# A norm guard moved to GpSimd, table work moved to the heads of the steps, zero matmuls left out, and tensors placed elsewhere

## The chip, the cores and the metric

The kernel runs on one core of one Trainium2 chip. The metric is the device time of one execution in microseconds; the median of 3 runs before the change is 4547.81 us (4546.17 to 4555.53). Differences of about 0.2% can be told from no change.

## What is computed

The input x has 8 images of 256 channels and 128 x 128 pixels. The first of two layers dominates. It normalises x by groups, projects it to 512 channels (8 heads of 32 point channels and 32 value channels), and cuts each image into four quarters (regions) of 64 x 64 pixels. In each region and head it forms 64 centres as block means. Each pixel is given to the centre with the largest cosine similarity, and the weighted values are summed by centre and spread back:

```python
nx = x_point / jnp.maximum(jnp.linalg.norm(x_point, axis=2, keepdims=True), 1e-12)
nc = c_point / jnp.maximum(jnp.linalg.norm(c_point, axis=2, keepdims=True), 1e-12)
sim = jax.nn.sigmoid(alpha * jnp.einsum('mlc,msc->mls', nx, nc) + beta)
max_v, max_i = sim.max(axis=2), sim.argmax(axis=2)
agg = cat_c.at[idx].add(mv[:, None] * cat_x)
agg = agg[:, :-1] / agg[:, -1:]
disp = mv[:, None] * agg[idx]
out = jnp.einsum('nchw,dc->ndhw', disp, Wm) + bm[None, :, None, None]
```

The result is added to x. The second layer normalises again by groups and multiplies each channel by a gate, which comes from channel statistics through two small matrices.

## The kernel before, in words

The pixels are worked in 512 groups of 256 pixels (4 rows of a region's 64 columns); 16 groups make a region, 64 an image. One loop of 543 steps runs on every engine, each with its own program order, and semaphores tie them together. In step i several groups are in work at once, at different ages. G0 = i is split into high and low parts (xh on ScalarE, line 936; xl on GpSimd, line 774). G1 = i - 1 is projected: yh, ysq on ScalarE (lines 918, 922), yl on VectorE (line 1130), and TensorE turns the squares (line 1365) so that VectorE can sum them to norms (norm, line 1147). G2 = i - 2 is compared with the centres, and its largest similarities, one-hot choices and weighted values are made (VectorE lines 1076, 1083, 1090, 1117, 1123). G3 = i - 3 is added to the region's sums on TensorE (line 1334). Groups 20 to 22 steps old get their averages back: TensorE gathers them (line 1319), ScalarE copies the spread similarities to mvx (line 904), VectorE multiplies (line 1143), ScalarE and GpSimd split the product (dh line 897, dl line 723), TensorE mixes it (a part of line 1187), VectorE adds it to x (line 1135).

All exact products of float32 are three matmuls of high and low parts, recorded at line 1187 in the helper `three`. In a step TensorE does, in this order: similarities (moving ch, cl), the projection of points (moving xh, xl), of values (moving wph, wpl), the mixing (moving dh, dl), the gather (line 1319), the sums (1334), the spread of similarities (1355), the turning of squares (1365). The value matmuls write PSUM bank 3, which the spread similarities of line 1355 also use, so they wait on s_mx until mvx has been copied. The projection of points shares bank 0 with the turned squares and waits on s_nc.

The guard is line 1150, at the end of VectorE's norm work: VectorE waits for its own reduction and writes rnorm, the norms' squares with a lower bound. ScalarE takes the logarithm (lnn, line 983) and the exponential (line 986), which gives the inverse norm, at the end of its step. At the head of its next step stand dh and mvx. VectorE's zarg (line 1083) needs the exponential.

GpSimd's order in a step is: dl (line 723, waits for dh), the second remainder of the values (line 727), every second step a band of the previous image scaled (fin, line 737), jobs that come once an image (pooled_blocks line 575, image_sums, gate_input, normalised, squared_centres and others), xl, in two steps of an image weights_low (line 551), and last the first remainder of the values (line 784, waits for line 1334 among others).

At each region's end, sums become a table of averages. In step 19 + 16 R ScalarE copies the sums out of PSUM (hold_totals, line 863), between the squares ysq and xh; GpSimd's table_mean (lines 634 to 644 and the first table part) starts behind line 727; VectorE inverts the counts (line 1113). In step 20 + 16 R GpSimd does table_rest (lines 624, 628) behind line 727, and TensorE's gather of that step needs it. Once a region, TensorE also opens the region's sums with a matmul of zeros that clears their PSUM bank (line 1327), and closes them with another (line 1339).

SBUF tensors are placed in the order of their declarations, one behind the other.

Of the kernel before, what the change touches and what calls it, by code (L numbers as in the profile page):

```python
# [12 lines left out]
P = 128  # L13
# [27 lines left out]
def cluster_block(nc, x, wp_t, bp_col, bv_diag, wm_t, bm_col, alpha, beta, w1_t, w2_t, first_centre, out):  # L41
# [64 lines left out]
    with ctx:  # L106
# [30 lines left out]
        ez = sb("ez", [P, 2, TILES * HEADS])  # L137
        zero = sb("zero", [P, 1, P], BF16)

        mvp = sb("mvp", [P, 2, P], BF16)  # L140
        mvt = sb("mvt", [P, PAIRS, P], BF16)
        sel = sb("sel", [P, 2, TILES, HEADS, CH], BF16)
        mvx = sb("mvx", [P, M * PX])
        dsq = sb("dsq", [P, M, PX])

        ws = sb("ws", [P, K, 2 * C])
        wph = sb("wph", [P, K, 2 * C], F32R)
# [4 lines left out]
        cl = sb("cl", [P, 2, M, HPM * CENTRES], F32R)  # L152
        tab = sb("tab", [P, 2, 3, KT, 2, CH], BF16)
        aggf = sb("aggf", [P, KT, CH])
        den = sb("den", [P, KT, 1])
# [359 lines left out]
        def _(pool):  # L515
# [199 lines left out]
            for i in range(STEPS):  # L715
                G0, G2, G3, JD = i, i - 2, i - 3, i - GATHER - 1
                if on(JD):
# [7 lines left out]
                if on(G3):  # L725
                    pool.wait_ge(s_r1, upto(G3))
                    pool.tensor_tensor(vals[:, REST2], vals[:, REST1], vtop[:, REST1],  # L727
                                       ALU.subtract).then_inc(s_v3, 1)
                R = (i - 20) // GROUPS
                if (i - 20) % GROUPS == 0 and 0 <= R < 4 * N:  # L730
                    table_rest(R)
                for n, b in scale_at(i):
# [46 lines left out]
                if on(G2):  # L779
                    pool.wait_ge(s_vs, upto(G2))  # L780
                    pool.wait_ge(s_vm, upto(G2))
                    pool.wait_ge(s_agg, upto(G2 - 1))
                    pool.wait_ge(s_mp, upto(G2 - 1))
                    pool.tensor_tensor(vals[:, REST1], vals[:, whole(G2)], vtop[:, whole(G2)],  # L784
                                       ALU.subtract).then_inc(s_r1, 1)


        @block.scalar
        def _(act):
# [96 lines left out]
            for i in range(STEPS):  # L886
# [11 lines left out]
                if on(JX):  # L898
                    act.wait_ge(s_ex, upto(JX))
                    act.wait_ge(s_d, upto(before(JX)))  # L900
                    if JX == late + 1:
                        act.wait_ge(s_agg, upto(NG - 1))
                    spread, _, _, _, _, x_bank = weighted_set(JX)
                    nc.scalar.activation(spread, x_bank[:, :], ACT.Copy).then_inc(s_mx, 1)  # L904
                for n, c in units_at(i - 1):
                    square_chunk(n, c)
# [17 lines left out]
                if i % PER == 0 and PER <= i < NG:  # L924
                    weights_high(i // PER, 0)
                R = (i - 19) // GROUPS
                if (i - 19) % GROUPS == 0 and 0 <= R < 4 * N:
                    hold_totals(R)
                if i % PER == 1 and PER < i < NG:
# [77 lines left out]
        def _(dve):  # L1007
# [3 lines left out]
            V.memset(tab[:, :, :, :, :, :], 0.0)  # L1011
            V.memset(zero[:, :, :], 0.0)
            V.memset(ones[:, :], 1.0)
# [51 lines left out]
            for i in range(STEPS):  # L1065
# [12 lines left out]
                if on(G2):  # L1078
                    dve.wait_ge(s_rk, upto(G2))
                    dve.wait_ge(s_rn, upto(G2))  # L1080
                    if (i - 20) % GROUPS == 0 and i >= 20:
                        dve.wait_ge(s_tread, upto((i - 20) // GROUPS))
                    V.tensor_tensor(zarg[:, G2 % 2], rank[:, :, :].rearrange("p t h -> p (t h)"), r_ps[G2 % 2],
                                    ALU.mult).then_inc(s_z, 1)
# [60 lines left out]
                if on(G1):  # L1145
                    dve.wait_ge(s_n2, upto(G1))
                    V.tensor_reduce(norm2[:, :], n_ps[:, :].rearrange("p (a c) -> p a c", c=CH), axis=AX.X,  # L1147
                                    op=ALU.add).then_inc(s_n2s, 1)
                    dve.wait_ge(s_n2s, upto(G1))
                    V.tensor_scalar(rnorm[:, :], norm2[:, :], NORM2_MIN, None, ALU.max).then_inc(s_nc, 1)  # L1150
                if on(J3) and J3 % GROUPS == GROUPS - 1:
# [27 lines left out]
        def _(pe):  # L1179
# [69 lines left out]
            for i in range(STEPS):  # L1249
# [23 lines left out]
                if on(G1):  # L1273
                    b = G1 % 2
                    pe.wait_ge(s_xl, upto(G1))
                    pe.wait_ge(s_nc, upto(G1 - 1))
                    if G1 % PER == 0:
# [45 lines left out]
                if on(G3):  # L1323
                    pe.wait_ge(s_z, upto(min(G3 + 1, NG - 1)))
                    if G3 % GROUPS == 0:
                        pe.wait_ge(s_tread, upto(G3 // GROUPS - 1))
                        mm(a_ps, zero[:, 0], zero[:, :, 0:AGG].broadcast_to([P, KT, AGG]), start=True, stop=False,
                           skip_group_check=True)
                    pe.wait_ge(s_v3, upto(G3))
                    for t in range(TILES):  # L1330
                        for kt in range(KT):
                            for j in range(2):
# [3 lines left out]
                                        vtop[:, parts(G3), t, h, :],  # L1336
                                        start=False, stop=False, skip_group_check=True)
                    if G3 % GROUPS == GROUPS - 1:
                        op = mm(a_ps, zero[:, 0], zero[:, :, 0:AGG].broadcast_to([P, KT, AGG]), start=False,
                                stop=True, skip_group_check=True)  # L1340
                    op.then_inc(s_agg, 1)
# [64 lines left out]
```

## Time and profile before

| | |
|---|---|
| median of 3 runs | 4547.81 us |
| lowest to highest | 4546.17 to 4555.53 us |
| the profiled execution: time | 4553.8 us |
| the profiled execution: span from first to last instruction | 4552.0 us |
| TensorE's mean granted clock | 0.981 of full speed |
| busy time of ScalarE and GpSimd | 2714.6 us, 3103.7 us |

The profile is of one execution. The span is its time from the first to the last instruction; 1.8 us lie around it. PE is TensorE, DVE is VectorE, ACT is ScalarE, POOL is GpSimd. A busy engine has work recorded; matmuls overlap in TensorE's pipeline, so starts of matmuls tell more than their ends. The idle time in front of an instruction is put down to the one that released it.

### The profile page before, as it was taken

The numbers are of one execution on the slowest core, as the hardware profiler recorded it, in microseconds if no ns is written. First come the engines' busy times: TensorE is split into PE (matmuls) and PEld (weight loads), VectorE is DVE, ScalarE is ACT, GpSimd is POOL, SyncE is SP. The second block draws the span as 40 slices with busy tenths as digits, with TensorE's granted clock in tenths as the row PEclk, the third lists the DMA queues.
The fourth block names the chain that finished last, engine by engine and source line by source line (L and its number), as shares of the span: only waits on it lengthen the run. The fifth ranks groups of instructions, "written<-read, shape, count | busy, mean of one in ns | idle before, by whom it ended". The sixth has DMA issues, their size and how long they took to land.

```text
span 4552.0 us, 131916 instructions
## 1 busy us (share of the span) xinstructions
PE 4150.9 (91%) x45648; PEld 3907.1 (86%) x45648; DVE 3975.9 (87%) x8406; ACT 2714.6 (60%) x8331; POOL 3103.7 (68%) x3525
## 2 busy tenths in 40 slices
PE   2788999999999999999999999999999999999982
PEld 1788889998899988899999898999888999989981
DVE  5887899998999989998999989999899988888872
ACT  5655566666666666666666666666666665555542
POOL 2455666677777777777777767777777777777762
PEclk9999999999999999999999999999999999999996
DMA  5554455587888978989999878888789986667668
GB/s 186 126 126 118 122 129 138 148 199 176 194 199 197 192 182 192 197 195 191 191 195 197 197 180 192 200 200 199 176 191 200 196 182 156 163 156 165 157 154 266
DMA packets 1865906, 810.31 MB, mean 178 GB/s; under 512 B 1670288, under 2 KB 1670688, under 8 KB 1865248
## 3 DMA queue, kind: packets, MB, share of 16 engines
q1 hardware_dynamic: 1865248, 801.86, 76.5%
q8 instruction: 373, 6.11, 0.6%
q14 instruction: 285, 2.33, 0.2%
HBM read 398.82 MB, written 260.05 MB: 145 GB/s over the span
## 4 chain that ended last, share of the span: by engine, by line
PE 67%; issue 7%; POOL 7%; DVE 6%; POOLq 4%; SPq 3%; DMA 3%; ACT 3%; ACTq 0%; DVEq 0%
PE bank L1187 47%; PE bank L1319 7%; PE bank L1365 5%; PE bank L1334 3%; PE bank L1355 2%; POOL vals L727 2%; DVE norm L1147 2%; POOLq L622 2%; POOL vals L784 1%; DVE rnorm L1150 1%; POOL dl L723 1%; DMA chunk<-x 1%; DMA out<-fin 1%; SPq L414 1%; POOL tab L624 1%
## 5 line engine op out<-in xcount | busy, mean ns | idle before, releaser
L723 POOL TENSOR_TENSOR dl<-dsq,dh 128x512 fp32r<-128x512 f32 x503 | 649.5, 1291 | 694.0 <-ACT dh L897 694.0
L983 ACT ACTIVATE lnn<-rnorm 128x16 f32<-128x16 f32 x512 | 110.8, 216 | 1466.8 <-DVE rnorm L1150 1466.8
L774 POOL TENSOR_TENSOR xl<-xr,xh 128x512 fp32r<-128x512 f32 x512 | 656.2, 1282 | 359.0 <-ACT xh L936 348.0
L1076 DVE TENSOR_REDUCE rank<-bank 128x8 f32<-128x512 f32 x1024 | 654.0, 677 | 15.4 <-PE bank L1187 14.8
L1090 DVE TENSOR_TENSOR hot<-bank,rank 128x512 bf16<-128x512 f32 x1024 | 656.4, 683 | 1.3 <-issue 1.3
L1187 PE MATMUL bank<-xh,wph 128*128 128x256 f32 x2048 | 587.5, 287 | 54.0 <-DVE rnorm L1150 38.7
L1187 PE MATMUL bank<-ch,yh 128*128 128x256 f32 x2048 | 629.2, 307 | 0.0
L1187 PE MATMUL bank<-wph,xh 128*128 128x256 f32 x2048 | 605.2, 295 | 6.0 <-ACT mvx L904 4.9
L784 POOL TENSOR_TENSOR vals<-vals 128x528 f32<-128x528 f32 x512 | 547.5, 1069 | 58.6 <-PE bank L1334 21.3
L1187 PE MATMUL bank<-cl,yh 128*128 128x256 f32 x2048 | 580.6, 283 | 0.0
L1187 PE MATMUL bank<-ch,yl 128*128 128x256 f32 x2048 | 579.7, 283 | 0.0
L1187 PE MATMUL bank<-dh,wmh 128*128 128x256 f32 x2012 | 563.3, 280 | 13.0 <-POOL dl L723 12.8
L1187 PE MATMUL bank<-xl,wph 128*128 128x256 f32 x2048 | 573.5, 280 | 0.0
L1187 PE MATMUL bank<-wpl,xh 128*128 128x256 f32 x2048 | 573.3, 280 | 0.0
L1187 PE MATMUL bank<-wph,xl 128*128 128x256 f32 x2048 | 573.1, 280 | 0.0
L1187 PE MATMUL bank<-xh,wpl 128*128 128x256 f32 x2048 | 572.8, 280 | 0.0
L1187 PE MATMUL bank<-dh,wml 128*128 128x256 f32 x2012 | 560.4, 279 | 0.0
L1187 PE MATMUL bank<-dl,wmh 128*128 128x256 f32 x2012 | 560.3, 278 | 0.0
L727 POOL TENSOR_TENSOR vals<-vals 128x528 f32<-128x528 f32 x512 | 548.2, 1071 | 1.4
L1147 DVE TENSOR_REDUCE norm<-bank 128x16 f32<-128x512 f32 x512 | 353.2, 690 | 169.6 <-PE bank L1365 169.1
L1319 PE MATMUL bank<-hot_t,tab 128*64 128x256 bf16 x6144 | 434.9, 277 | 45.1 <-POOL tab L624 45.1
L1130 DVE SCALAR_TENSOR_TENSOR yl<-bank,bpf,yh 128x256 fp32r<-128x256 f32 x1024 | 445.2, 476 | 25.1 <-ACT ysq L922 17.9
(203 smaller groups left out, 12758.2 us busy)
## 6 DMA issues: line engine op xcount, KB each, us to landing
xr<-x SPq DMA_DIRECT2D x1024, 128.0 KB, 2.6
mixed<-xr SPq DMA_DIRECT2D x480, 256.0 KB, 2.8
chunk<-x SPq DMA_DIRECT2D x448, 256.0 KB, 4.1
fin<-mixed SPq DMA_DIRECT2D x448, 256.0 KB, 3.9
out<-fin SPq DMA_DIRECT2D x896, 128.0 KB, 3.2
xr<-x SPq DMA_DIRECT2D x64, 256.0 KB, 6.6
hot_t<-hot SPq DMA_TRANSPOSE x1024, 3.1
out<-hot_t SPq DMA_DIRECT2D x18, 512.0 KB, 5.8
```

The lines of the kernel that those rows point to most:

```text
L723: pool.tensor_tensor(d_low[:, :, :], d_all[:, :, :], d_high[:, :, :].bitcast(F32), ALU.subtract).then_inc(s_dl, 1)
L727: pool.tensor_tensor(vals[:, REST2], vals[:, REST1], vtop[:, REST1], ALU.subtract).then_inc(s_v3, 1)
L774: pool.tensor_tensor(xl[:, G0 % 2], xr[:, G0 % SLOTS], xh[:, G0 % 2].bitcast(F32), ALU.subtract).then_inc(s_xl, 1)
L784: pool.tensor_tensor(vals[:, REST1], vals[:, whole(G2)], vtop[:, whole(G2)], ALU.subtract).then_inc(s_r1, 1)
L1076: op = V.tensor_reduce(rank[:, t], sims[t], axis=AX.X, op=ALU.max)
L1090: V.tensor_tensor(hot[:, G2 % 2, t].rearrange("p (h s) -> p h s", h=HEADS), sims[t], rank[:, t].rearrange("p (h o) -> p h o", o=1).broadca ...
L1130: op = V.scalar_tensor_tensor(yl[:, m], y_ps[:, m], bpf[:, G1 // PER % 2, m:m + 1], yh[:, m].bitcast(F32), ALU.add, ALU.subtract)
L1147: V.tensor_reduce(norm2[:, :], n_ps[:, :].rearrange("p (a c) -> p a c", c=CH), axis=AX.X, op=ALU.add).then_inc(s_n2s, 1)
L1187: op = mm(out, a, b, start=i == 0, stop=i == len(passes) - 1)
L1319: op = mm(g_bank[64 * j:64 * j + 64, m * PX:(m + 1) * PX], tab[:, J1 // GROUPS % 2, part, kt].rearrange("p j c -> p (j c)"), hot_t[:, J1 % ...
L1334: op = mm(a_ps[64 * j:64 * j + 64, kt].rearrange("p (q c) -> p q c", q=PARTS), hot[:, G3 % 2, t, h * CENTRES:(h + 1) * CENTRES], vtop[:, p ...
L1365: op = nc.tensor.transpose(n_ps[:, c:c + P], ysq[:, m, t * P:(t + 1) * P], ident[:, :])
```

## The change

The guard moves from VectorE to the end of GpSimd's step (`rnorm`, behind line 784), where it waits for the reduction; the reduction waits for the guard of the group before, and TensorE's projection of points now waits for the reduction and no longer for the guard. table_rest moves from behind line 727 to the head of GpSimd's step, in front of dl. hold_totals moves from behind ysq to behind mvx on ScalarE; VectorE's zarg waits for it one step earlier than before. The two matmuls with zeros of each region go, with their tensor and its memset; the first real matmul on each half of the partitions carries the start flag instead. In SBUF sel moves behind tab, and 1 KB per partition that nothing uses stands in front of ws. So the small tensors and mvt move down by 256 bytes, mvx and dsq by 2304, ws to tab by 1280, and what follows sel moves up by 768.

```diff
-        zero = sb("zero", [P, 1, P], BF16)
-        sel = sb("sel", [P, 2, TILES, HEADS, CH], BF16)
         mvx = sb("mvx", [P, M * PX])
         dsq = sb("dsq", [P, M, PX])
+        apart = sb("apart", [P, 256])
         ws = sb("ws", [P, K, 2 * C])
...
         tab = sb("tab", [P, 2, 3, KT, 2, CH], BF16)
+        sel = sb("sel", [P, 2, TILES, HEADS, CH], BF16)
...
             for i in range(STEPS):
+                R = (i - 20) // GROUPS
+                if (i - 20) % GROUPS == 0 and 0 <= R < 4 * N:
+                    table_rest(R)
                 if on(JD):
...
-                R = (i - 20) // GROUPS
-                if (i - 20) % GROUPS == 0 and 0 <= R < 4 * N:
-                    table_rest(R)
...
                     pool.tensor_tensor(vals[:, REST1], vals[:, whole(G2)], vtop[:, whole(G2)],
                                        ALU.subtract).then_inc(s_r1, 1)
+                if on(G1):
+                    pool.wait_ge(s_n2s, upto(G1))
+                    pool.tensor_scalar(rnorm[:, :], norm2[:, :], NORM2_MIN, None, ALU.max).then_inc(s_nc, 1)
...
                     nc.scalar.activation(spread, x_bank[:, :], ACT.Copy).then_inc(s_mx, 1)
+                R = (i - 19) // GROUPS
+                if (i - 19) % GROUPS == 0 and 0 <= R < 4 * N:
+                    hold_totals(R)
                 for n, c in units_at(i - 1):
...
-                R = (i - 19) // GROUPS
-                if (i - 19) % GROUPS == 0 and 0 <= R < 4 * N:
-                    hold_totals(R)
...
-                    if (i - 20) % GROUPS == 0 and i >= 20:
-                        dve.wait_ge(s_tread, upto((i - 20) // GROUPS))
+                    if (i - 19) % GROUPS == 0 and i >= 19:
+                        dve.wait_ge(s_tread, upto((i - 19) // GROUPS))
...
                     dve.wait_ge(s_n2, upto(G1))
+                    dve.wait_ge(s_nc, upto(G1 - 1))
                     V.tensor_reduce(norm2[:, :], n_ps[:, :].rearrange("p (a c) -> p a c", c=CH), axis=AX.X,
                                     op=ALU.add).then_inc(s_n2s, 1)
-                    dve.wait_ge(s_n2s, upto(G1))
-                    V.tensor_scalar(rnorm[:, :], norm2[:, :], NORM2_MIN, None, ALU.max).then_inc(s_nc, 1)
...
-                    pe.wait_ge(s_nc, upto(G1 - 1))
+                    pe.wait_ge(s_n2s, upto(G1 - 1))
...
-                        mm(a_ps, zero[:, 0], zero[:, :, 0:AGG].broadcast_to([P, KT, AGG]), start=True, stop=False,
-                           skip_group_check=True)
...
-                                        start=False, stop=False, skip_group_check=True)
-                    if G3 % GROUPS == GROUPS - 1:
-                        op = mm(a_ps, zero[:, 0], zero[:, :, 0:AGG].broadcast_to([P, KT, AGG]), start=False,
-                                stop=True, skip_group_check=True)
+                                        start=first and t == 0 and kt == 0, stop=last and t == TILES - 1,
+                                        skip_group_check=True)
```

## Rows read from the trace of the kernel before

**Rows 1.** The page: busy time, share of the span and instructions of each engine.

```profile
PE 4150.9 (91%) x45648; PEld 3907.1 (86%) x45648; DVE 3975.9 (87%) x8406; ACT 2714.6 (60%) x8331; POOL 3103.7 (68%) x3525
```

**Rows 2.** Waits: who waited for whom, us in total, times, longest us.

```profile
DVE norm L1147 <- PE bank L1365: 169.1, 402, 1.3
...
DVE den L1113 <- POOL den L638: 100.2, 32, 3.6
```

**Rows 3.** Timeline, an ordinary step: start us, us, engine, line, [idle before <-releaser].

```profile
2099.91 0.36 PE L1187 MATMUL bank<-wph,xh 128*128 128x256 f32 x1
...
2104.39 1.07 POOL L784 TENSOR_TENSOR vals<-vals 128x528 f32<-128x528 f32 x1 [0.15 <-issue]
...
2105.00 0.69 DVE L1147 TENSOR_REDUCE norm<-bank 128x16 f32<-128x512 f32 x1 [0.51 <-PE bank L1365]
...
2105.73 0.17 DVE L1150 TENSOR_SCALAR rnorm<-norm 128x16 f32<-128x16 f32 x1
...
2105.94 0.22 ACT L983 ACTIVATE lnn<-rnorm 128x16 f32<-128x16 f32 x1 [2.77 <-DVE rnorm L1150]
...
2106.43 0.62 ACT L897 ACTIVATE dh<-dsq 128x512 fp32r<-128x512 f32 x1
...
2106.96 0.58 ACT L904 ACTIVATE mvx<-bank 128x512 f32<-128x512 f32 x1
...
2107.13 1.28 POOL L723 TENSOR_TENSOR dl<-dsq,dh 128x512 fp32r<-128x512 f32 x1 [1.67 <-ACT dh L897]
...
2107.43 0.28 PE L1187 MATMUL bank<-xh,wpl 128*128 128x256 f32 x1
...
2107.68 0.36 PE L1187 MATMUL bank<-wph,xh 128*128 128x256 f32 x1
```

**Rows 4.** Groups by form, GpSimd: small tensor_scalars; count, then busy us, mean ns.

```profile
L638 POOL TENSOR_SCALAR den<-csq 128x4 f32<-128x4 f32 x32 | 7.4, 231 | 5.2 <-issue 5.2
...
L559 POOL TENSOR_SCALAR small<-small 128x2 f32<-128x2 f32 x16 | 3.1, 193 | 2.6 <-issue 2.6
```

**Rows 5.** The guard: its group by form, and its line (ns shortest/median/longest).

```profile
L1150 DVE TENSOR_SCALAR rnorm<-norm 128x16 f32<-128x16 f32 x512 | 179.9, 351 | 17.5
...
L1150 DVE TENSOR_SCALAR rnorm<-norm x512: 174/175/1308, 104.8 to 4386.4; 128x16 f32<-128x16 f32 x171
```

**Rows 6.** Timeline of the next step, in which GpSimd adds up pooled blocks.

```profile
2110.92 1.70 POOL L575 TENSOR_TENSOR pl<-pool 128x128 f32<-128x128 f32 x4
2112.56 1.29 POOL L774 TENSOR_TENSOR xl<-xr,xh 128x512 fp32r<-128x512 f32 x1
2113.81 1.07 POOL L784 TENSOR_TENSOR vals<-vals 128x528 f32<-128x528 f32 x1
...
2113.92 0.21 ACT L983 ACTIVATE lnn<-rnorm 128x16 f32<-128x16 f32 x1 [1.97 <-DVE rnorm L1150]
```

**Rows 7.** Timeline of a region's change, steps 19 and 20 of its 16-step cycle.

```profile
2004.27 0.43 POOL L634 TENSOR_TENSOR csq<-crs 128x132 f32<-128x132 f32 x1 [1.29 <-ACT crs L863]
...
2005.44 0.23 POOL L638 TENSOR_SCALAR den<-csq 128x4 f32<-128x4 f32 x1 [0.16 <-issue]
...
2005.70 0.18 DVE L1113 RECIPROCAL den<-den 128x4 f32<-128x4 f32 x1 [3.03 <-POOL den L638]
...
2010.50 0.21 ACT L983 ACTIVATE lnn<-rnorm 128x16 f32<-128x16 f32 x1 [3.95 <-DVE rnorm L1150]
...
2014.16 0.62 POOL L624 CAST tab<-aggf 64x128 bf16<-64x128 f32 x2
...
2015.97 0.62 POOL L624 CAST tab<-aggf 64x128 bf16<-64x128 f32 x2
2017.15 1.53 POOL L737 TENSOR_SCALAR fin<-fin,small 128x512 f32<-128x512 f32 x2 [0.56 <-issue]
...
2019.98 0.21 ACT L983 ACTIVATE lnn<-rnorm 128x16 f32<-128x16 f32 x1 [4.34 <-DVE rnorm L1150]
```

**Rows 8.** Groups by form, TensorE: the closing matmul with zeros; busy us, mean ns.

```profile
L1339 PE MATMUL bank<-zero 128*128 128x396 bf16 x32 | 11.1, 348 | 0.0
```

More of the change, by code:

```diff
@@ L715, in _ @@
             for i in range(STEPS):
-                G0, G2, G3, JD = i, i - 2, i - 3, i - GATHER - 1
+                G0, G1, G2, G3, JD = i, i - 1, i - 2, i - 3, i - GATHER - 1
+                R = (i - 20) // GROUPS
+                if (i - 20) % GROUPS == 0 and 0 <= R < 4 * N:
+                    table_rest(R)
                 if on(JD):
@@ L1011, in _ @@
             V.memset(tab[:, :, :, :, :, :], 0.0)
-            V.memset(zero[:, :, :], 0.0)
             V.memset(ones[:, :], 1.0)
@@ L1326, in _ @@
                         pe.wait_ge(s_tread, upto(G3 // GROUPS - 1))
-                        mm(a_ps, zero[:, 0], zero[:, :, 0:AGG].broadcast_to([P, KT, AGG]), start=True, stop=False,
-                           skip_group_check=True)
                     pe.wait_ge(s_v3, upto(G3))
+                    first, last = G3 % GROUPS == 0, G3 % GROUPS == GROUPS - 1
                     for t in range(TILES):
```

## The prediction

> **What bounds the kernel now.** I read the page's busy line first: TensorE (PE) is busy for 91% of the span, VectorE (DVE) for 87% [rows 1]. Neither share decides, so I went to the waits. The norm reduction waited for TensorE's transposes in 402 of 512 steps; VectorE is the later one in the other 110 at most [rows 2]. So in most steps VectorE has slack and something around TensorE sets the pace. The timeline of one ordinary step shows what. The reader is to follow it backwards from the first value matmul (line 1187, wph,xh) at 2107.68. The matmul before it started at 2107.43, and matmuls of that line otherwise follow each other by about 0.115: it was held. It shares PSUM bank 3 with the spread similarities and waits until ScalarE (ACT) has copied them to mvx, which ended at 2106.96 + 0.58 = 2107.54, 0.14 before. ScalarE ran mvx straight behind dh, the inverse norm and lnn, and lnn (2105.94) waited for the guard rnorm, the guard for the norm reduction, the reduction for the transposes, which follow the value matmuls on TensorE [rows 3]. That is a closed loop through four queues: v matmuls to transposes, norm, guard, lnn, exp, dh, mvx, v again. It is 2107.68 - 2099.91 = 7.77 us long, and 512 x 7.77 = 3978 us of the 4552. What lengthens the piece norm-to-lnn lengthens the step; what shortens it gives at most the hold before v, 2107.43 + 0.115 to 2107.68, or 0.13.
>
> **The guard, ordinary steps.** Before: norm ends at 2105.00 + 0.69, lnn starts at 2105.94, so 0.25 for wait, 0.17 of work and wait [rows 3]. After: VectorE to GpSimd (POOL), the work there, GpSimd to ScalarE. The first handover has no clean row; ScalarE to GpSimd takes 2107.13 - (2106.43 + 0.62) = 0.08 [rows 3], taken for it. The last is like den to its reciprocal, 2005.70 - (2005.44 + 0.23) = 0.03 [rows 7]. The work, a 128x16 maximum with a constant, lies between GpSimd's small tensor_scalars of 193 and 231 ns [rows 4]; I take 0.23, since 16 elements are more than either has. Sum 0.08 + 0.23 + 0.03 = 0.34, so lnn is 0.09 to 0.10 later; with 193 ns, 0.06. GpSimd is free in such a step: its last subtract ended at 2104.39 + 1.07 = 2105.46, before the norm did [rows 3]. The hold in front of v can't cover it, because the hold is this chain. I count 335 steps: 512, less the first 48 (loads of the next image and a pipeline not yet full), less three at each of 29 later region changes (87), less the 42 counted next. 335 x 0.10 = **+33 us** (21 to 36).
>
> A rule speaks against my price. The Trainium skill, GPSIMD Engine Reference, section 4.1, prefers VectorE for elementwise work but says that one-input operations run on GpSimd at roughly line rate. By it the guard would cost there what it costs here, 0.17, this term would be about 335 x 0.04 = 13, and the whole sum 20 us lower; the trace, with 193 ns for two elements, doesn't agree.
>
> **The guard, steps in which GpSimd is late.** VectorE's guard was also held: 351 ns on average over 512, against 174 at least [rows 3, 5]; 179.9 - 512 x 0.175 = 90 us [rows 5]. That goes away, but look at what it waited for. In a step in which GpSimd also adds up pooled blocks (1.70), its subtract xl ended at 2112.56 + 1.29 = 2113.85, the guard slipped in, and lnn began at 2113.92. The next subtract, vals of line 784, ran until 2114.88, under ScalarE's work [rows 6]. After the change the guard stands in GpSimd's queue *behind* line 784: 2114.88 + 0.23 + 0.03 = 2115.14, 1.2 later, and behind it wait lnn, exp, dh, mvx and v, and GpSimd's own dl, which needs dh. What used to run beside ScalarE's chain now stands in it. Such extra GpSimd jobs fall outside region changes in six steps of an image: weights_low twice (i mod 64 = 0, 1), image_sums (22), gate_input (24), pooled_blocks (48), normalised (60). With seven images, 42 steps x 1.2, less 0.15 of slack at two of the six: **+49 us**. The bounds are 0, if these steps had other slack, and 1.3 x 42 = 55.
>
> **The table at the heads, and the totals.** At a region's change two steps carry GpSimd's table work. In the first, GpSimd waited 1.29 for ScalarE's copy of the totals (line 863), which stood behind the squares, the exponentials, yh and ysq; VectorE stood 3.03 for the count [rows 7], 100.2 us over 32 regions [rows 2]. The copy now comes right behind mvx, so table_mean starts behind line 727 and everything through xl is 1.27 earlier. There too lnn (2010.50) came 0.07 behind xl, as in [rows 6], so xl now ends at 2010.43 - 1.27 = 2009.16. But the guard follows line 784, which adds its 1.07 less the 0.04 by which neighbours overlap on GpSimd: 2009.16 + 1.03 + 0.23 + 0.03 = 2010.45. Gain 0.05 [rows 6, 7]; VectorE's zarg, which now waits for the copy, is about 0.3 later, under VectorE's remaining wait for the count. In the second step table_rest, 2014.16 to 2015.97 + 0.62, or 2.43, with drains 2.7, moves in front of dl. It fills the 1.19 in which GpSimd waits for dh (lnn 2105.94 to dl 2107.13 [rows 3]). From lnn at 2010.45: table to 2013.15, then dl 1.25, line 727 1.03 (as 784), fin 1.49, xl 1.25, line 784 1.03, guard and handover 0.26, each less the overlap, give 2019.46; with 0.1 for handovers 2019.56 against 2019.98 [rows 3, 6, 7]: gain about 0.4. TensorE's mixing matmuls then wait for dl, which ends at 2014.40, but the tables that TensorE used to wait for are there. In regions whose old guard was held for over a microsecond (longest 1308 [rows 5]; here it was 0.39) the gain is up to 1.2; I take 0.9. If GpSimd's 0.56 of idle before fin [rows 7] comes with table_rest, it is less by 0.5.
>
> **No matmuls with zeros.** Each lasts 0.35 [rows 8]. The opening one stood under VectorE's wait for the count and gives nothing while GpSimd sets these steps. The closing one stood before the transposes of an ordinary step, so it gives up to 0.35; I take 0.3. A region gives 0.05 + 0.9 + 0.3 = 1.25; over 31, **-39 us** (0.3 each, 10, to 1.9 each, 59).
>
> **Addresses.** sel, zero and the padding move other tensors by up to 2304 bytes. No row shows what an address does. Subtracts of equal size on differently placed tensors take 1.28 and 1.29 [rows 3, 6], under 1%; on the 5 us of TensorE in the loop that is 0.04 a step, so 0, with 20 us either way. VectorE's memset of zero is outside the loop.
>
> **Sum.** 33 + 49 - 39 = +43. The profiled execution took 4553.8 us, 6.0 over the median of the runs, so 4596.8 stands for **4590** in a measurement.
>
> **Rivals.**
> - *VectorE sets the pace, and is freed.* Rows for it: 87% busy, 110 norms that didn't wait for TensorE [rows 1, 2]. If these steps hang on VectorE alone, each gives 0.35 less the 0.05 by which neighbours overlap, 33 us; with v not held by mvx as a rule, the two guard terms are 0 and the table's 39 stays: 4548 - 72 = 4476. Against it: mvx to v in [rows 3]. It decides if v follows its predecessor by 0.115. The Trainium skill, SBUF, section "Who interferes with whom", says that a VectorE tensor_scalar between SBUF operands in its two-port mode and a GpSimd instruction exclude each other for a whole instruction; by that rule the 90 us that the guard was held [rows 5] come back. The trace agrees on the holding, with 351 against 174 ns. Chance with the smaller gains of the same sign (late steps with slack, a region worth twice my figure): 0.30.
> - *It cancels.* The late steps have slack enough for half their price (25) and a region gives 1.9 (59): 33 + 25 - 59 = -1, 4547. It needs two terms wrong together: 0.12.
> - *My forecast,* GpSimd's queue in the norm chain, 4590, for slower: 0.58. Its own range is 4555 to 4630: 21 + 25 - 39 = 7 below, 36 + 55 - 10 = 81 above, on 4548.
>
> A measurement of this kernel can tell about 0.2% (9 us) from no change. The range for 8 in 10 reaches from 4490, most of the first rival with the addresses' 20 us, to 4635.
>
> **What would show it.** Right: lnn's releaser is the guard on GpSimd; from norm's end to lnn 0.34 in ordinary steps, which take 7.87; mvx to v still 0.14; lnn directly behind line 784 and the guard in the six late steps; VectorE's wait for the count down from 3.0 to about 1.5, TensorE's wait for the tables gone and one for dl in its place. Wrong: v following its predecessor without a hold, ordinary steps at or under 7.77, line 784 ending before the norm in the late steps.

## The result, and the profile after

The changed kernel takes 4583.26 us (median of 4 runs, 4578.3 to 4585.49), beside 4548.22 (4 runs) of the kernel before: a ratio of 1.0073, with a 95% interval of 1.0055 to 1.009. It is slower by 35 us; the prediction was 4590. The profiled execution took 4582.85, its span 4581.1, at a mean granted clock of 0.984 of full speed (before 0.981), so the clock isn't the cause.

The page's busy line of the kernel after, and under it the first line of its chain that ended last:

```profile
PE 4108.4 (90%) x45584; PEld 3873.8 (85%) x45584; DVE 3846.1 (84%) x7893; ACT 2709.6 (59%) x8331; POOL 3216.1 (70%) x4037
...
PE 45%; POOL 21%; issue 12%; ACT 7%; POOLq 7%; DMA 3%; SPq 2%; DVE 2%; ACTq 1%; DVEq 0%
```

In the kernel before, that second line of the page reads:

```profile
PE 67%; issue 7%; POOL 7%; DVE 6%; POOLq 4%; SPq 3%; DMA 3%; ACT 3%; ACTq 0%; DVEq 0%
```

VectorE and TensorE have become less busy and GpSimd more [rows 1]. All the same the time went up: 21% of the chain is GpSimd's now, where it was 7%.

The waits of the kernel after (who waited for whom, us in total, times, longest us):

```profile
ACT lnn L986 <- POOL rnorm L788: 1586.3, 512, 8.6
...
DVE norm L1150 <- PE bank L1363: 187.4, 390, 1.3
...
PE bank L1188 <- ACT mvx L907: 126.2, 163, 1.6
...
POOL rnorm L788 <- DVE norm L1150: 110.8, 311, 1.7
...
DVE den L1115 <- POOL den L638: 41.9, 31, 2.7
...
PE bank L1188 <- POOL dl L726: 35.5, 36, 4.5
...
PE bank L1320 <- POOL tab L624: 5.7, 1, 5.7
```

The same waits of TensorE in the kernel before:

```profile
PE bank L1319 <- POOL tab L624: 45.1, 31, 7.3
...
PE bank L1187 <- POOL dl L723: 12.8, 7, 3.8
...
PE bank L1187 <- ACT mvx L904: 4.9, 14, 1.3
```

The logarithm waits for GpSimd in all 512 steps. The guard waits for the norm in 311 only; in the other 201 it stood behind GpSimd's own work. VectorE's wait for the count fell from 100.2 to 41.9 us [rows 2]. TensorE waits less for the tables and more for dl, and its waits for mvx, the end of the loop that the prediction follows, grew from 4.9 to 126.2 us.

The timeline of the ordinary step that [rows 3] show (start us, us, engine, line, [idle before <-releaser]), in the kernel after:

```profile
2106.20 1.07 POOL L784 TENSOR_TENSOR vals<-vals 128x528 f32<-128x528 f32 x1 [0.39 <-PE bank L1334]
...
2106.81 0.69 DVE L1150 TENSOR_REDUCE norm<-bank 128x16 f32<-128x512 f32 x1 [0.51 <-PE bank L1363]
...
2107.60 0.24 POOL L788 TENSOR_SCALAR rnorm<-norm 128x16 f32<-128x16 f32 x1 [0.33 <-DVE norm L1150]
...
2107.87 0.22 ACT L986 ACTIVATE lnn<-rnorm 128x16 f32<-128x16 f32 x1 [3.14 <-POOL rnorm L788]
...
2108.89 0.58 ACT L907 ACTIVATE mvx<-bank 128x512 f32<-128x512 f32 x1
...
2109.24 0.28 PE L1188 MATMUL bank<-xh,wpl 128*128 128x256 f32 x1
...
2109.61 0.36 PE L1188 MATMUL bank<-wph,xh 128*128 128x256 f32 x1
```

From the norm's end (2107.50) to lnn it is 0.37 now: 0.10, 0.24 of work, 0.03. It was 0.25. Behind it nothing changed: mvx ends at 2109.47 and the value matmuls start 0.14 later, held as before.

The next step, with pooled blocks, as in [rows 6], in the kernel after:

```profile
2114.51 1.28 POOL L774 TENSOR_TENSOR xl<-xr,xh 128x512 fp32r<-128x512 f32 x1
...
2114.70 0.69 DVE L1150 TENSOR_REDUCE norm<-bank 128x16 f32<-128x512 f32 x1 [0.52 <-PE bank L1363]
...
2115.76 1.06 POOL L784 TENSOR_TENSOR vals<-vals 128x528 f32<-128x528 f32 x1
...
2116.80 0.24 POOL L788 TENSOR_SCALAR rnorm<-norm 128x16 f32<-128x16 f32 x1
...
2117.07 0.22 ACT L986 ACTIVATE lnn<-rnorm 128x16 f32<-128x16 f32 x1 [3.52 <-POOL rnorm L788]
```

The norm is ready at 2115.39, the guard starts 1.41 later, straight behind line 784. From lnn to lnn this step takes 2117.07 - 2107.87 = 9.20; before it took 2113.92 - 2105.94 = 7.98 [rows 3, 6].

The region change of [rows 7] in the kernel after:

```profile
2002.24 0.58 ACT L866 ACTIVATE crs<-bank,cols 128x396 f32<-128x396 f32 x1
...
2004.21 0.44 POOL L634 TENSOR_TENSOR csq<-crs 128x132 f32<-128x132 f32 x1
...
2005.66 0.18 DVE L1115 RECIPROCAL den<-den 128x4 f32<-128x4 f32 x1 [1.31 <-POOL den L638]
...
2010.36 1.06 POOL L784 TENSOR_TENSOR vals<-vals 128x528 f32<-128x528 f32 x1
2011.51 0.25 POOL L788 TENSOR_SCALAR rnorm<-norm 128x16 f32<-128x16 f32 x1
...
2011.79 0.21 ACT L986 ACTIVATE lnn<-rnorm 128x16 f32<-128x16 f32 x1 [5.27 <-POOL rnorm L788]
...
2011.91 0.62 POOL L624 CAST tab<-aggf 64x128 bf16<-64x128 f32 x2 [0.15 <-issue]
...
2020.88 0.22 ACT L986 ACTIVATE lnn<-rnorm 128x16 f32<-128x16 f32 x1 [3.60 <-POOL rnorm L788]
```

GpSimd no longer waits for the totals (1.29 before [rows 7]). The second of the two steps takes 2020.88 - 2011.79 = 9.09 where it took 9.48 [rows 7].

To place the difference I took the time from one lnn to the next for each step from 48 on, after minus before, and added it up by the prediction's kinds of step: 333 ordinary ones, 45 late ones, 87 at region changes (three at each of 29). Late steps are counted by their place in the image; three of the 45, at the end of the run, carry no such job. The same was done for every experiment. The sums are us, one profiled execution of each kernel against that of the kernel before; the last column is the measured ratio of times. What lies ahead of the first lnn and behind the last is in none of the columns.

| kernel | ordinary | late | region | steps before 48 | ratio (95%) |
|---|---|---|---|---|---|
| the change | +20.5 | +46.9 | -23.3 | -10.6 | 1.0073 (1.0055 to 1.009) |
| e1: guard back on VectorE | -10.5 | 0.0 | -45.5 | -1.3 | 0.9874 (0.986 to 0.9889) |
| e2: guard ahead of line 784 | -1.0 | +6.6 | -29.0 | -9.8 | 0.9936 (0.9919 to 0.9952) |
| e3: guard's move alone | +27.9 | +46.6 | +51.8 | -1.0 | 1.0284 (1.0269 to 1.0299) |
| e4: old addresses | +19.8 | +46.7 | -23.0 | -9.9 | 1.0076 (1.0061 to 1.0091) |
| e5: table moves alone | -0.7 | -0.3 | -49.0 | -5.0 | 0.988 (0.9865 to 0.9895) |
| e6: no zeros alone | -8.3 | -0.3 | -1.1 | +2.5 | 0.9975 (0.9965 to 0.9986) |
| e7: guard in the logarithm | -43.2 | -23.6 | -46.8 | -7.0 | 0.9731 (0.9715 to 0.9747) |
| e8: guard twice | +147.3 | +65.1 | +16.4 | +1.7 | 1.0503 (1.0486 to 1.0521) |
| e9: table_rest back | +22.8 | +47.6 | +14.0 | -9.8 | 1.0163 (1.0147 to 1.0178) |
| e10: e7, table_rest behind dl | -49.0 | -24.4 | -82.0 | -7.2 | 0.9648 (0.9633 to 0.9662) |

### The profile page after: what moved, and what is told of

Read it like the earlier page. It is cut to its first block, busy times and chain, and to the rows that moved or that the text cites. A ratio compares the mean times of both kernels' runs of the same rounds, so it can differ in the third digit from the quotient of the medians.

```text
span 4581.1 us, 132299 instructions
## 1 busy us (share of the span) xinstructions
PE 4108.4 (90%) x45584; PEld 3873.8 (85%) x45584; DVE 3846.1 (84%) x7893; ACT 2709.6 (59%) x8331; POOL 3216.1 (70%) x4037
## 4 chain that ended last, share of the span: by engine, by line
PE 45%; POOL 21%; issue 12%; ACT 7%; POOLq 7%; DMA 3%; SPq 2%; DVE 2%; ACTq 1%; DVEq 0%
PE bank L1188 33%; POOL vals L784 5%; PE bank L1320 4%; POOL xl L774 3%; PE bank L1363 3%; POOL fin L737 3%; POOL dl L726 3%; POOL vals L730 2%; PE bank L1334 2%; POOLq L622 2%; ACT dh L900 2%; POOL rnorm L788 1%; ACT ysq L928 1%; PE bank L1353 1%; ACT xh L939 1%
## 5 line engine op out<-in xcount | busy, mean ns | idle before, releaser
L774 POOL TENSOR_TENSOR xl<-xr,xh 128x512 fp32r<-128x512 f32 x512 | 655.2, 1280 | 321.1 <-ACT xh L939 310.2
L1188 PE MATMUL bank<-wph,xh 128*128 128x256 f32 x2048 | 606.9, 296 | 152.9 <-ACT mvx L907 126.2
L1188 PE MATMUL bank<-xh,wph 128*128 128x256 f32 x2048 | 577.0, 282 | 31.1 <-POOL xl L774 31.0
L1188 PEld LDWEIGHTS bank<-wph,xh 128*128 128x128 f32 x2048 | 385.5, 188 | 229.0 <-issue 229.0
```

The source lines that it names most:

```text
L774: pool.tensor_tensor(xl[:, G0 % 2], xr[:, G0 % SLOTS], xh[:, G0 % 2].bitcast(F32), ALU.subtract).then_inc(s_xl, 1)
L1188: op = mm(out, a, b, start=i == 0, stop=i == len(passes) - 1)
```

## The experiments

**Is it the guard's place?** e1 is the changed kernel with the guard back on VectorE:

```diff
-                    dve.wait_ge(s_nc, upto(G1 - 1))
                     V.tensor_reduce(norm2[:, :], n_ps[:, :].rearrange("p (a c) -> p a c", c=CH), axis=AX.X,
                                     op=ALU.add).then_inc(s_n2s, 1)
+                    dve.wait_ge(s_n2s, upto(G1))
+                    V.tensor_scalar(rnorm[:, :], norm2[:, :], NORM2_MIN, None, ALU.max).then_inc(s_nc, 1)
...
-                if on(G1):
-                    pool.wait_ge(s_n2s, upto(G1))
-                    pool.tensor_scalar(rnorm[:, :], norm2[:, :], NORM2_MIN, None, ALU.max).then_inc(s_nc, 1)
```

> The changed kernel with the norm guard back on VectorE behind its reduction (TensorE still waits for the reduction). Theory A (the guard's place on GpSimd costs both the handover and the late steps; the table moves and the missing matmuls with zeros are a gain): with the guard off GpSimd, ScalarE's logarithm no longer waits for line 784 in any step, so the table steps get their own gain as well, about 1.3 us in step 19 and 1.6 us in step 20 of each of 31 regions and 0.3 us for the zeros: about 4548 - 98 = 4450 us, 4440 to 4500. By my prediction's sum taken term by term (33 and 49 out, -39 kept) it would be 4548 - 39 = 4509. Theory B (the table moves or the new addresses are what costs): it stays at about 4583, or at least above 4548.

4488.97 us. The guard's place costs 94 us, and the rest of the change is a gain of 58. The late steps' excess is gone to the last tenth. But the table steps gave 45.5 and not some 90: step 19 gave 1.45 a region, step 20 only 0.09. The timeline of e1 says why. From the first step of the region change of [rows 7] to the head of the second:

```profile
1985.01 1.28 POOL L774 TENSOR_TENSOR xl<-xr,xh 128x512 fp32r<-128x512 f32 x1
...
1985.61 0.70 DVE L1149 TENSOR_SCALAR rnorm<-norm 128x16 f32<-128x16 f32 x1
...
1986.24 1.07 POOL L784 TENSOR_TENSOR vals<-vals 128x528 f32<-128x528 f32 x1
...
1986.35 0.21 ACT L983 ACTIVATE lnn<-rnorm 128x16 f32<-128x16 f32 x1 [3.94 <-DVE rnorm L1149]
...
1990.12 1.27 POOL L726 TENSOR_TENSOR dl<-dsq,dh 128x512 fp32r<-128x512 f32 x1 [0.22 <-issue]
```

On VectorE the guard is held too: it lasts 0.70 instead of 0.174 [rows 5] and ends at 1986.31, 0.02 behind GpSimd's xl. The Trainium skill (SBUF — State Buffer, section "Who interferes with whom") has a two-port VectorE tensor_scalar and a GpSimd instruction exclude each other; this row agrees. The hold ends with xl, before line 784, which therefore runs under ScalarE's chain. So line 784 fills GpSimd's wait for dh, and table_rest at the head has little idle time left to fill: dh was done at 1987.47, but dl, behind table_rest, starts only at 1990.12. The waits of TensorE in e1:

```profile
PE bank L1186 <- POOL dl L726: 66.7, 37, 3.6
...
PE bank L1318 <- POOL tab L624: 6.5, 2, 5.7
```

What TensorE no longer waits for the tables (45.1 us before, 6.5 in e1) it now waits for dl (12.8 before, 66.7 in e1). That part of my expectation was wrong.

**The guard alone.** e3 is the kernel before with the guard's move and nothing else:

```diff
+                if on(G1):
+                    pool.wait_ge(s_n2s, upto(G1))
+                    pool.tensor_scalar(rnorm[:, :], norm2[:, :], NORM2_MIN, None, ALU.max).then_inc(s_nc, 1)
...
+                    dve.wait_ge(s_nc, upto(G1 - 1))
...
-                    dve.wait_ge(s_n2s, upto(G1))
-                    V.tensor_scalar(rnorm[:, :], norm2[:, :], NORM2_MIN, None, ALU.max).then_inc(s_nc, 1)
...
-                    pe.wait_ge(s_nc, upto(G1 - 1))
+                    pe.wait_ge(s_n2s, upto(G1 - 1))
```

> The kernel before with the guard's move to GpSimd behind line 784 and nothing else of the change. Theory A (the guard costs, the table moves pay part of it back): the handover of about 0.1 us in some 335 ordinary steps and 1.1 us in some 45 late ones, and about 1 us in step 20 and in step 19 of a region, which now have the guard behind late GpSimd work as well: 4548 + 20 + 47 + about 20 = 4635, 4610 to 4650. Theory B (the addresses cost, the guard costs nothing): 4548.

4674.91 us, 128 more than before and 25 above the range that I gave. The late steps came as expected (+46.6), the ordinary ones cost 27.9 where I had 20. The region changes cost 51.8 where I had about 20: line 784 stands in front of the guard there as well, +1.27 in step 19 and +0.47 in step 20.

**In front of line 784.** e2 is the changed kernel with the guard one place earlier in GpSimd's order:

```diff
+                if on(G1):
+                    pool.wait_ge(s_n2s, upto(G1))
+                    pool.tensor_scalar(rnorm[:, :], norm2[:, :], NORM2_MIN, None, ALU.max).then_inc(s_nc, 1)
                 if on(G2):
                     pool.wait_ge(s_vs, upto(G2))
...
-                if on(G1):
-                    pool.wait_ge(s_n2s, upto(G1))
-                    pool.tensor_scalar(rnorm[:, :], norm2[:, :], NORM2_MIN, None, ALU.max).then_inc(s_nc, 1)
```

> The changed kernel with GpSimd's guard in front of line 784 instead of behind it. Theory A (in the late steps the price is that the guard stands behind line 784 of 1.07 us, in the ordinary ones it is the handover alone): the late steps' 47 us that the traces show come back, the ordinary steps' 20 us stay: about 4536, 4525 to 4550; the 87 table steps may give some more. Theory B (the handover between the engines is the whole price, the late steps are long for another reason): about 4583, within 10. Theory C (what it gives in the late steps it loses in others, because line 784 then waits for the reduction and TensorE's next projection waits for line 784's result): 4583 or above.

4516.42 us. The late steps went from +46.9 to +6.6, which shows that line 784 was their price. The step of [rows 6] in e2:

```profile
2090.82 1.28 POOL L774 TENSOR_TENSOR xl<-xr,xh 128x512 fp32r<-128x512 f32 x1
2092.08 0.24 POOL L781 TENSOR_SCALAR rnorm<-norm 128x16 f32<-128x16 f32 x1
2092.28 1.07 POOL L787 TENSOR_TENSOR vals<-vals 128x528 f32<-128x528 f32 x1
...
2092.36 0.22 ACT L986 ACTIVATE lnn<-rnorm 128x16 f32<-128x16 f32 x1 [2.48 <-POOL rnorm L781]
```

lnn is again just behind xl. It came out 20 below the expectation, since I had kept the ordinary steps' +20. The typical ordinary step still pays the handover (the median from norm's end to lnn is 0.370, as in the change). But in steps 9, 25, 41 and 59 of an image line 784 had held the guard on VectorE (in step 41 of one image for 0.69, until 0.03 behind the end of line 784); in e2 these steps are 0.33 to 0.42 shorter than before, which is 15.6 of the 21.5 that the ordinary steps gained over the change.

**The addresses.** e4 is the changed kernel with each tensor where it was:

```diff
+        zero = sb("zero", [P, 1, P], BF16)
+        sel = sb("sel", [P, 2, TILES, HEADS, CH], BF16)
...
-        apart = sb("apart", [P, 256])
...
-        sel = sb("sel", [P, 2, TILES, HEADS, CH], BF16)
```

> The changed kernel with every tensor at its address of the kernel before (selector back in its place, no padding, the tensor of zeros reserved and not used). Theory A (the places cost nothing or a few us): 4583, within 9. Theory B (the new places carry the loss): down by up to 35, to about 4548. Theory C (the new places help the changed kernel): up, 4592 to 4620.

4580.43 us, within the measurement's 9 us of the change, and the step kinds agree to 0.7 us. The places cost nothing that these measurements can tell.

**The table moves alone.** e5 is the kernel before with these two moves:

```diff
             for i in range(STEPS):
+                R = (i - 20) // GROUPS
+                if (i - 20) % GROUPS == 0 and 0 <= R < 4 * N:
+                    table_rest(R)
                 if on(JD):
...
-                R = (i - 20) // GROUPS
-                if (i - 20) % GROUPS == 0 and 0 <= R < 4 * N:
-                    table_rest(R)
...
                     nc.scalar.activation(spread, x_bank[:, :], ACT.Copy).then_inc(s_mx, 1)
+                R = (i - 19) // GROUPS
+                if (i - 19) % GROUPS == 0 and 0 <= R < 4 * N:
+                    hold_totals(R)
...
-                R = (i - 19) // GROUPS
-                if (i - 19) % GROUPS == 0 and 0 <= R < 4 * N:
-                    hold_totals(R)
...
-                    if (i - 20) % GROUPS == 0 and i >= 20:
-                        dve.wait_ge(s_tread, upto((i - 20) // GROUPS))
+                    if (i - 19) % GROUPS == 0 and i >= 19:
+                        dve.wait_ge(s_tread, upto((i - 19) // GROUPS))
```

> The kernel before with only the table work moved (table_rest to the head of GpSimd's step, the copy of the totals behind mvx). Theory A (from the run with the guard back on VectorE: the copy of the totals gives all of it, some 1.4 us in step 19 of a region; table_rest at the head gives nothing while the guard is on VectorE, because line 784 already fills GpSimd's wait for dh there): 31 x 1.4 = 43, so about 4504, 4495 to 4512. Theory B (my prediction's figures without the guard: 1.3 in step 19 and about 1.6 in step 20): 31 x 2.9 = 90, about 4457. Theory C (my prediction's figures as they stood, 0.05 and 0.9): about 4518.

4499.22 us: Theory A. Step 19 gave 1.47, step 20 gave 0.21. The run has both moves; that the copy of the totals gives step 19's gain is read from where the gain lies, and no run has the copy's move alone.

**table_rest, with the guard on GpSimd.** e9 is the changed kernel with only table_rest back behind the second remainder:

```diff
             for i in range(STEPS):
-                R = (i - 20) // GROUPS
-                if (i - 20) % GROUPS == 0 and 0 <= R < 4 * N:
-                    table_rest(R)
                 if on(JD):
...
+                R = (i - 20) // GROUPS
+                if (i - 20) % GROUPS == 0 and 0 <= R < 4 * N:
+                    table_rest(R)
                 for n, b in scale_at(i):
```

> The changed kernel with table_rest back behind the second remainder of the values, everything else as in the change. Theory A (with the guard behind line 784, GpSimd stands idle for 1.2 us in front of dl, and table_rest at the head fills that; this is where step 20 gained 0.9): step 20 goes back up by about 1.1, 31 x 1.1 = 34, about 4617, 4610 to 4625. Theory B (table_rest at the head gave nothing, as in the run with the guard on VectorE, and step 20 gained through the copy of the totals): 4583, within 9.

4625.65 us, 42 more than the change and just above the range of Theory A. The lost time is seen on GpSimd's timeline of the same region change in e9:

```profile
2030.38 0.25 POOL L788 TENSOR_SCALAR rnorm<-norm 128x16 f32<-128x16 f32 x1
2031.86 1.29 POOL L723 TENSOR_TENSOR dl<-dsq,dh 128x512 fp32r<-128x512 f32 x1 [1.23 <-ACT dh L900]
...
2034.32 0.62 POOL L624 CAST tab<-aggf 64x128 bf16<-64x128 f32 x2 [0.15 <-issue]
```

GpSimd stands for 1.23 in front of dl, which table_rest fills in the change (there, tab follows the guard at once). Step 20 went up by (14.5 + 21.9) / 29 = 1.26; step 19 stayed, at -2.6 in all where the change has -3.2, so its gain doesn't come from table_rest. So the same edit is worth 1.26 a region with the guard on GpSimd, and with the guard on VectorE at most the 0.1 to 0.2 that step 20 gave with both table moves (e1, e5): it fills an idle time that the guard's move makes.

**The zeros.** e6 is the kernel before without them:

```diff
-                        mm(a_ps, zero[:, 0], zero[:, :, 0:AGG].broadcast_to([P, KT, AGG]), start=True, stop=False,
-                           skip_group_check=True)
...
-                                        start=False, stop=False, skip_group_check=True)
-                    if G3 % GROUPS == GROUPS - 1:
-                        op = mm(a_ps, zero[:, 0], zero[:, :, 0:AGG].broadcast_to([P, KT, AGG]), start=False,
-                                stop=True, skip_group_check=True)
+                                        start=first and t == 0 and kt == 0, stop=last and t == TILES - 1,
+                                        skip_group_check=True)
```

> The kernel before without the two matmuls with zeros of each region and nothing else. Theory A (the closing one stands on the path of an ordinary step, the opening one under VectorE's wait for the count): 31 x 0.3 to 0.4, 9 to 12 us, about 4536. Theory B (neither is on the path): 4547. Theory C (both are): 31 x 0.7 = 22, about 4525.

4542.68 us, 10 less than before, with a ratio of 0.9975 (0.9965 to 0.9986). In step 18, where the closing matmul was, 8.6 us went over 29 regions, 0.30 each (9.4 in e1, which lacks them too); step 19, with the opening one, changed by 0.02.

**The dose.** e8 issues GpSimd's guard twice:

```diff
                     pool.wait_ge(s_n2s, upto(G1))
+                    pool.tensor_scalar(rnorm[:, :], norm2[:, :], NORM2_MIN, None, ALU.max)
+                    pool.drain()
                     pool.tensor_scalar(rnorm[:, :], norm2[:, :], NORM2_MIN, None, ALU.max).then_inc(s_nc, 1)
```

> The changed kernel with GpSimd's guard issued twice, one behind the other (the second gives the same values). In the changed kernel a guard takes 0.244 us, and instructions of GpSimd that wait for each other lie 0.14 to 0.16 apart, so the logarithm comes about 0.39 us later. Theory A (norm, guard, logarithm, exponential, product, mvx and the value matmuls form the loop that sets nearly every step): all of it shows in 333 ordinary, 45 late and 87 table steps, 465 x 0.39 = 181, about 4764, 4740 to 4775. Theory B (the loop sets only part of the steps, or there is slack behind the logarithm): well under that, 4600 to 4700.

4779.13 us, 196 above the change. The ordinary step of [rows 3] on GpSimd, in e8:

```profile
2200.05 0.24 POOL L788 TENSOR_SCALAR rnorm<-norm 128x16 f32<-128x16 f32 x1 [0.32 <-DVE norm L1152]
2200.44 0.25 POOL L790 TENSOR_SCALAR rnorm<-norm 128x16 f32<-128x16 f32 x1 [0.15 <-issue]
```

The second costs 0.39 and the ordinary steps grew by (147.3 - 20.5) / 333 = 0.38, the late ones by 0.40, the region's by 0.46. What is added between norm and logarithm lengthens the step by nearly as much: the loop sets the pace. The time is 4 above the range that I gave, since another 12.3 of the 196 lie in the steps before 48, which I had not counted.

**No guard instruction.** e7 is the changed kernel with the bound inside the logarithm:

```diff
-                    act.wait_ge(s_nc, upto(G1))
-                    nc.scalar.activation(lnn[:, :], rnorm[:, :], ACT.Ln, scale=LN_SCALE)
+                    act.wait_ge(s_n2s, upto(G1))
+                    nc.scalar.activation(lnn[:, :], norm2[:, :], ACT.Ln, scale=LN_SCALE, bias=guard).then_inc(s_nc, 1)
...
-                if on(G1):
-                    pool.wait_ge(s_n2s, upto(G1))
-                    pool.tensor_scalar(rnorm[:, :], norm2[:, :], NORM2_MIN, None, ALU.max).then_inc(s_nc, 1)
...
+            V.memset(guard, LN_SCALE * NORM2_MIN)
```

> The changed kernel with no guard instruction on any engine: ScalarE's logarithm reads the norms' squares and adds the bound (scaled, 1e-24 on the squares) as its bias, so an added bound takes the place of a maximum. Theory A (the handover norm to guard to logarithm sets the ordinary step, and in the steps in which the guard on VectorE was held by GpSimd's xl the hold is on the path too): against the run with the guard back on VectorE (4489) another 0.13 us, the whole hold in front of the value matmuls, in 333 ordinary steps (43) and up to the 70 us of its guards' holds: about 4400, 4370 to 4450. Theory B (ordinary steps are set by something else): not below 4470.

4427.23 us, 2.7% less than before. The ordinary step of [rows 3], in e7:

```profile
2048.54 0.69 DVE L1148 TENSOR_REDUCE norm<-bank 128x16 f32<-128x512 f32 x1 [0.51 <-PE bank L1361]
...
2049.27 0.31 ACT L983 ACTIVATE lnn<-norm,cols 128x16 f32<-128x16 f32 x1 [2.57 <-DVE norm L1148]
...
2050.97 0.28 PE L1186 MATMUL bank<-xh,wpl 128*128 128x256 f32 x1
2051.11 0.36 PE L1186 MATMUL bank<-wph,xh 128*128 128x256 f32 x1
```

lnn follows the norm by 0.04, and the first value matmul follows its predecessor by 0.14 where it was 0.25 [rows 3]. The 43.2 of the table hold step 18's zeros as well; against e1, which differs in the guard alone, the ordinary steps fell by 32.7, 0.098 each and 0.113 in the median. That is nearly the hold of 0.13 that the prediction gave. It is also nearly what the chain itself became shorter by, 0.21 for the guard less 0.09 for the longer logarithm, so this run doesn't tell which of the two set the gain. The late steps fell as well, by 0.52 each: no GpSimd instruction holds a guard, where in the kernel before their guards had been held for 19.1 in all. But step 20 grew by 0.65: TensorE waits for dl behind table_rest at the head (75.8 us, below).

**table_rest behind dl.** e10 is e7 with table_rest between dl and the second remainder:

```diff
             for i in range(STEPS):
-                R = (i - 20) // GROUPS
-                if (i - 20) % GROUPS == 0 and 0 <= R < 4 * N:
-                    table_rest(R)
                 if on(JD):
...
+                R = (i - 20) // GROUPS
+                if (i - 20) % GROUPS == 0 and 0 <= R < 4 * N:
+                    table_rest(R)
                 if on(G3):
                     pool.wait_ge(s_r1, upto(G3))
```

> The run without a guard instruction (bound in the logarithm), with table_rest moved from the head to between dl and the second remainder of the values. In that run TensorE waited 76 us for dl, 37 times, since table_rest stands in front of dl in step 20. Theory A (those waits are the price of table_rest at the head once ScalarE's logarithm doesn't wait for GpSimd; the mixing matmuls, about 1.5 us, can then run while table_rest does): 31 x 1.0 to 1.5 us back, 4427 - 39 = 4388, 4375 to 4400. Theory B (TensorE's gather then waits for the tables as long as the mixing did for dl): 4427, within 10.

4388.21 us: Theory A, 3.5% less than the kernel before, 4.3% less than the change. TensorE's waits for dl and for the tables in e7 (us in total, times, longest):

```profile
PE bank L1186 <- POOL dl L726: 75.8, 37, 4.1
...
PE bank L1318 <- POOL tab L624: 6.5, 2, 5.7
```

and in e10:

```profile
PE bank L1318 <- POOL tab L624: 23.3, 32, 7.2
...
PE bank L1186 <- POOL dl L723: 12.3, 6, 2.7
```

82 became 36, 46 less. Step 20 fell by 46.9 over the 29 regions, 12.1 came back in the step behind it, and the time fell by 39.

## Why the prediction was right, point by point

- **The loop.** Right in most steps. e7 and e8 shorten and lengthen the piece from norm to logarithm, and the step follows: down by 0.098 on average of the 0.13 that the hold allows, up by 0.38 of 0.39. The sign that was to decide it, counted over the 333 ordinary steps of the traces: the first value matmul starts more than 0.13 behind its predecessor in 278 before, 288 after and 150 in e7, and nearly always 0.12 to 0.17 behind the end of mvx (270, 281 and 150). In the 55 other steps of the kernel before, this hold isn't there.
- **The guard's price.** Right, a little low. I had 0.08 + 0.23 + 0.03 = 0.34; this case's rows give 0.10 + 0.24 + 0.03, and over all ordinary steps the median from norm's end to lnn went from 0.242 to 0.371. The group of the guard in the kernel after (count, busy us, mean ns of one, idle before):

```profile
L788 POOL TENSOR_SCALAR rnorm<-norm 128x16 f32<-128x16 f32 x512 | 125.5, 245 | 117.2 <-DVE norm L1150 110.8
```

  The rule that speaks of one-input operations at roughly line rate on GpSimd (the Trainium skill, GPSIMD Engine Reference, section 4.1) would have had 0.17 here; 245 ns beside VectorE's 174 decide against it for a tile of 16 elements per partition.
- **The ordinary steps' sum.** Predicted +33, in e3 +27.9. The typical step pays 0.12 instead of 0.10, but 35 of the 333 became shorter by over 0.05. The clearest are steps 6 and 38 of an image, 14 in all, 0.20 shorter each: on VectorE's timeline of step 198 before, one instruction follows the other from norm to norm without a gap, the guard (0.18 and its wait of 0.03) among them, and in the kernel after the same chain runs without it. There the first rival, VectorE sets the pace, holds; what shortens the other 21 is not shown.
- **The late steps.** Right: 1.2 x 42, less some slack, or 49 predicted; 46.9 over 45 steps measured. The 42 with a job make 46.3 of it, 1.10 each, and e2 shows that it is line 784.
- **Table, totals and zeros.** Predicted -39, of which 9 for the zeros; measured -23.3 in the region steps and -8.6 for the zeros in step 18 (e6). The first step's gain of 0.05 came as 0.02 or nothing in steps 19 and 35 of an image, -0.05 in step 3, and 0.43 in step 51. The second's 0.9 is the term that was too large: 0.75 on average. In steps 4, 20 and 36 it was 0.91 to 1.06 on average over the images, in the one of [rows 7], for which I had worked out 0.4, it was 0.39; but in step 52 it was 0.16 on average, with nothing or a loss in six images of eight. The wait of some 1.2 in front of dl, from which I took it, was right (1.23 in e9).
- **Addresses.** Right, nothing (e4).
- **The sum.** From step 48 on it was +44.1, predicted +43. That it came so near is in part luck: the costs were set 6 too high (29.1 for the ordinary steps without the zeros' 8.6, and 46.9, where I had 33 and 49), and the gains 7 too high (31.9 for 39). What I left out is the time before step 48, 10.6 less. e4 and e9 keep nearly all of it (9.9 and 9.8), so neither the addresses nor table_rest's place carry it. With the guard back on VectorE (e1) only 1.3 is left, but the guard's move alone (e3) has 1.0 and the table moves alone (e5) 5.0; how it comes about stays open. Another 3.9 went up to the first lnn. There the profiled execution of the kernel before was itself late: in all ten experiments too the first lnn comes 0.6 to 4.1 earlier than in it. So I don't count this to the change.
- **What I hadn't seen.** The parts don't add up. Guard alone +128, table moves alone -53, zeros alone -10 make 65; together they are 35. The missing 30 is mostly table_rest, which pays 1.26 a region behind a late guard and next to nothing otherwise (e9 against e5): over the 29 regions, step 20 has +13.6 in e3 and -6.1 in e5, but -21.9 in the change, 29.4 less than the two together. My prediction reckoned with the guard in its new place and so got the sum right, but it could not have said what the table moves are worth by themselves; what I expected of e1 shows it.

## What to carry to other kernels

An engine's share of the span says little about whether it can take over a small operation: look where in its queue the operation will stand, and what runs in front of it in the steps in which that engine is late. Follow the loop that sets the pace and ask whether a link can go altogether rather than to another engine: with the other edits in place, taking the guard's instruction out gained 62 us over its place on VectorE (e7, e1), where its move to GpSimd lost 94. And price a reordering with the other edits in place; its worth here was 0.2 at most or 1.26 us, depending on the idle time that another edit made.

## What the runs showed of the hardware that I had not expected

- The VectorE guard ends with the GpSimd instruction that holds it: 0.02 behind xl in e1, 0.03 behind line 784 in step 41, and 0.027 to 0.036 behind the end of a GpSimd instruction for all 153 guards of over 0.25 us in the kernel before. So a hold of up to 1308 ns [rows 5] adds almost nothing behind GpSimd's end: an instruction on VectorE slipped in between two of GpSimd's, while as a link of GpSimd's own queue it must stand behind one of them.
- A logarithm with a bias read from SBUF takes 0.31 instead of the 0.22 us without one at 128x16 (e7 and the kernel after). It gave back 0.09 of the 0.2 that the missing guard freed.
- 2.3 KB of movement in SBUF changed no step kind by more than 0.7 us over the whole run (e4).
